# Classing the output columns of the band matrices modulo seven instead of eight

## The diff under test

The 32 output columns are put into seven classes (column modulo 7) where they were in eight. With a kernel seven wide every input column reaches exactly one output column of each class. A block has seven spread products; the first three banks hold two classes each and the fourth one class. Classes 0 to 3 have five output columns and classes 4 to 6 have four, so that the banks have 10, 10, 8 and 4 copies where they had 8 each. The order of fills and copies, and the engine of each bank, stay.

```diff
-NEAR = 8
-FILLS = NEAR // 2
+NEAR = KS
+FILLS = (NEAR + 1) // 2
...
         def band_columns(par, f):
 
-            for u in range(2):
+            for u in range(min(2, NEAR - 2 * f)):
                 src = SPREAD[f][:, u * CB * SLOTS:(u + 1) * CB * SLOTS].rearrange("p (t r c) -> p t c r", r=ROWS, c=CB)
                 for wo in range(2 * f + u, W, NEAR):
...
                     pe.wait_ge(band_out[f], k)
-                for u in range(2):
+                for u in range(min(2, NEAR - 2 * f)):
                     n = 2 * f + u
                     ins = T.matmul(SPREAD[f][:, u * CB * SLOTS:(u + 1) * CB * SLOTS], spread[:, n * P:(n + 1) * P],
```

## The computation

```python
x = x + attention(group_norm(x))                  # qkv, softmax over 32x32 heads, projection
weight = codebook[idx] * signs                    # (256, 7, 7), one 7x7 kernel per channel
y = conv(group_norm(x), weight, padding=3, feature_group_count=256)
x = x + y + bias
```

## The kernel as it stood

| what | value |
|---|---|
| three runs | 507.63, 509.27, 510.01 us (median 509.27) |
| profiled execution: its own time | 506.93 us |
| profiled execution: span in the profile | 505.1 us |
| TensorE matmuls busy | 460.6 us (91%) |
| VectorE busy | 422.0 us (84%) |
| ScalarE busy | 335.3 us (66%) |
| copies out of the spread banks on ScalarE (line 552) | 488, 153.6 us busy, 530 ns each |
| mean granted TensorE clock | 0.987 of full speed |

### One profiled run, no edit

How to read it: one execution, slowest core, us unless ns; L and a number is a source line. 1 busy time by engine, 2 the same in 40 slices (tenths; PEclk the granted TensorE clock), 3 DMA queues, 4 the chain that set the end, 5 groups by cost and what they waited for, 6 DMA issues and landing times.

```text
span 505.1 us, 10092 instructions
## 1 busy us (share of the span) xinstructions
PE 460.6 (91%) x3162; PEld 397.3 (79%) x3162; DVE 422.0 (84%) x1102; ACT 335.3 (66%) x824; POOL 171.7 (34%) x181
## 2 busy tenths in 40 slices
PE   2849989989889988989999999989999999999995
PEld 2637768767766766776687788989999999999994
DVE  4787888878877887887898656799999999999894
ACT  1345756775676567567766466778888888788850
POOL 4210143234314323431443336606153333426020
PEclk9978999999999999999999999999999999999998
DMA  7643574446545544654444000244436172543445
GB/s 225 196 85 57 142 169 84 126 125 134 117 125 127 96 117 122 136 113 125 126 84 80 5 17 23 56 114 117 124 104 179 59 217 79 151 112 116 115 133 138
DMA packets 115339, 57.74 MB, mean 114 GB/s; under 512 B 74546, under 2 KB 109054, under 8 KB 115294
## 3 DMA queue, kind: packets, MB, share of 16 engines
q1 hardware_dynamic: 115308, 57.37, 45.3%
HBM read 24.69 MB, written 17.05 MB: 83 GB/s over the span
## 4 chain that ended last, share of the span: by engine, by line
PE 40%; DVE 22%; issue 15%; POOL 10%; ACT 6%; DMA 3%; SPq 2%; DVEq 0%; POOLq 0%; ACTq 0%
PE bank L1073 11%; PE bank L1075 10%; PE bank L1074 10%; POOL band L453 5%; PE bank L979 3%; POOL columns_room L430 3%; DVE bn L690 3%; DVE band L734 3%; ACT band L534 3%; PE bank L924 2%; DVE bias L798 2%; DVE squares L718 1%; DVE nt_room L853 1%; DVE yT L897 1%; ACT band L552 1%
## 5 line engine op out<-in xcount | busy, mean ns | idle before, releaser
L552 ACT ACTIVATE band<-bank,edge 128x192 f32<-128x192 f32 x488 | 153.6, 530 | 31.8 <-PE bank L1075 26.4
L1073 PE MATMUL bank<-yT,band 128*128 (+1 forms) x512 | 104.2, 285 | 1.3 <-DVE nt_room L895 1.3
L504 POOL TENSOR_TENSOR yT<-yT,soft_room 128x2048 f32 (+3 forms) x20 | 67.6, 3391 | 104.4 <-DMA soft_room<-shift_rows 103.7
L453 POOL TENSOR_TENSOR band<-band 128x1024 f32<-128x1024 f32 (+2 forms) x45 | 61.7, 1372 | 111.0 <-DVE band L734 94.2
L1075 PE MATMUL bank<-yT,band 128*128 (+1 forms) x512 | 99.1, 275 | 0.0
L1074 PE MATMUL bank<-yT,band 128*128 (+1 forms) x512 | 95.7, 269 | 0.0
L979 PE MATMUL bank<-nt_room,yT 128*128 128x256 f32 x384 | 86.8, 380 | 0.0
L1073 PEld LDWEIGHTS bank<-yT,band 128*128 128x128 f32 x512 | 77.6, 192 | 3.2 <-issue 1.7
L979 PEld LDWEIGHTS bank<-nt_room,yT 128*128 128x128 f32 x384 | 72.2, 190 | 9.2
L1074 PEld LDWEIGHTS bank<-yT,band 128*128 128x128 f32 x512 | 77.8, 192 | 0.0
L1075 PEld LDWEIGHTS bank<-yT,band 128*128 128x128 f32 x512 | 77.8, 192 | 0.0
(11 more groups left out here) (113 smaller groups left out, 643.7 us busy)
## 6 DMA issues: line engine op xcount, KB each, us to landing
out<-yT SPq DMA_DIRECT2D x15, 1024.0 KB, 5.8
yT<-in_x SPq DMA_DIRECT2D x11, 1024.0 KB, 5.4
band<-in_x SPq DMA_DIRECT2D x4, 1024.0 KB, 5.4
weights<-table_rows SPq DMA_DIRECT2D x16, 256.0 KB, 3.3
soft_room<-shift_rows SPq DMA_DIRECT2D x16, 128.0 KB, 6.1
yT<-in_x SPq DMA_DIRECT2D x2, 512.0 KB, 4.2
out<-yT SPq DMA_DIRECT2D x2, 512.0 KB, 3.8
band<-band SPq DMA_TRANSPOSE x30, 4.3
```

The lines of the kernel that those rows point to most:

```text
L453: ins = pool.tensor_tensor(sq[u][:, :, 0:half_rows], sq[u][:, :, 0:half_rows], sq[u][:, :, half_rows:2 * half_rows], ALU.add)
L504: return pool.tensor_tensor(own, own, shifts[:, u, chans, images].rearrange("p c b -> p b c").unsqueeze(3) .to_broadcast([P, images.stop - ...
L552: ins = nc.scalar.activation(dst, src, ACT.Copy, scale=keep)
L1073: T.matmul(dst[:, c, :, :], band[:, par, CB + ch, :], src, start=True, stop=False)
```

## On the chip

The edit cost 1.7% of the run time.

The changed kernel takes 516.85 us (median of 4 runs, 516.63 to 517.57), the kernel before took 508.45 us (4 runs, 507.2 to 510.01: the three shown above and one more). The ratio is 1.0166 with a 95% interval from 1.0132 to 1.0200: slower by 6.7 to 10.2 us.

A forecast was written before the change was run, and what follows sets the result against it. TensorE was taken to set the convolution's pace, its first fill waiting for ScalarE's bank 0 copies. 12 x 0.60 = 7.2 us plus about 0.6 us at the changeover, about +8 on 509.3, gave 517.3 us, range 514.3 to 519.6.

The forecast's parts named there:

- The wait for the first bank ended last already, by a hair, and two more copies would move it by 0.61 us.: At a block's first fill, TensorE already waits for ScalarE's bank 0 copies in 11 blocks; two more copies add 0.61 us.
- The second refill comes 0.07 us later, the third and fourth are free.: Ten copies need 3.07 us against 3.00 between fills, +0.07 us; later fills wait less than TensorE's own work.
- The removed product (one of eight spread products) gives back 0.085 us a block.: In TensorE's order two spread products take 0.17 us, so dropping one saves 0.085 us a block.
- So 0.60 us a block, 12 blocks.: Per block +0.61 + 0.07 - 0.085 = +0.60 us; thirteen blocks have fills, 11 the wait: about 12 x 0.60 = 7.2 us.
- The changeover from the attention to the convolution costs 0.6 us, by two more copies on ScalarE.: At the changeover ScalarE copies banks 0 and 2, 18 copies where there were 16, adding about 0.6 us.
- the 8 us of the sum: Whole kernel: 7.2 us from the blocks and about 0.6 us at the changeover, together about +8 us.

## Afterwards

### Why the prediction was right, and where a step of it missed

The main cause of the slowdown is a wait of TensorE for ScalarE: the first refill of a spread bank, early in a block, must wait until all copies out of that bank are done, and the change made those copies ten where they were eight. In the trace the refill starts 3.35 us after the first copy, 2.73 before, and a block takes 12.49 us in place of 11.73; over the twelve blocks after the opening this is 9.13 us. Two runs show that it is this wait. With the same seven classes, but the bank of four copies taken first, the kernel took 503.95 us; with the banks left as the change has them, but the refills one or no channel pair later, it took 504.00 us. In both no wait for the copies is left, and both are faster than the kernel before (507.13 us in the runs beside them).

Point by point:

- *The wait for the first bank ended last already, by a hair, and two more copies would move it by 0.61 us.* Right: it moved by 0.62 us. That ScalarE was idle for 1.7 us of a block was no reserve, because its start hangs on the end of TensorE's block.
- *The second refill comes 0.07 us later, the third and fourth are free.* Right in part. The second refill came 3.03 us after the first, 3.00 before, so at this place it was 0.03 us. The third refill waited for no copies, but it came 2.97 us after the second, 2.86 before: the matmuls next to a refill that had to wait follow it at a wider distance, and this 0.11 us had no term in the sum. The fourth refill still came 2.86 us after the third.
- *The removed product (one of eight spread products) gives back 0.085 us a block.* This step missed. In the changed kernel the product stood behind the signal that lets ScalarE start and ahead of the wait for the first bank, and whatever TensorE saves there it waits longer. With the eighth product put back and all else as in the changed kernel, a block took 12.51 us, not 12.57, and the wait was 0.64 us in place of 0.71. The product was worth something only where the wait was gone: with the bank of four copies first, the interval behind the refill with one product was 2.77 us, where the others were 2.86.
- *So 0.60 us a block, 12 blocks.* Measured were 0.76 us: 0.62 + 0.03 + 0.11, with nothing to take off. The count of 12 came out, for a reason that the prediction did not have: in the changed kernel all 13 blocks with refills have the wait, but in the first of them TensorE waited later for VectorE anyway, and that wait fell from 1.29 to 0.68 us, so that this block took only 0.04 us more.
- *The changeover from the attention to the convolution costs 0.6 us, by two more copies on ScalarE.* The stretch from ScalarE's first copy out of a spread bank to the start of its copies during block 1 grew by 0.58 us. The rows of ScalarE show where it began: its next work, a copy of attention results (line 570), starts 3.04 us after the first copy, 2.43 before. But the number of copies does not set it alone: ScalarE's copies for the first two blocks together are 40 in both kernels (18 and 22, before 16 and 24), and with the bank of four copies first, where it makes 14 for the first block, the stretch was 22.73 us, still more than the 22.45 before. No run took this step apart from the rest.

```profile
303.25 0.69 ACT L570 ACTIVATE yT<-bank 128x512 f32<-128x512 f32 x1
```

```profile
304.82 0.70 ACT L570 ACTIVATE yT<-bank 128x512 f32<-128x512 f32 x1
```

The first row is of the kernel before (first copy at 300.82), the second of the changed one (301.78).

The forecast was 517.3 us and the kernel took 516.85. That it came so close is in part luck. The effect by the traces, 9.75 us, is larger than the 8 us of the sum; against that, the forecast had started from 509.27 us, and the kernel before had a median of 508.45 us with a fourth run, and of 507.13 us in the eight runs beside the experiments.

### What to carry to other kernels

When two engines pass a buffer back and forth, draw the loop and find the wait that ends last at each handover; an engine with idle time can still set the pace, if its start hangs on the other one. Uneven shares then want the small one first, where the other engine needs it soonest. A saving counts only if it lies between the last release and the next one: what is saved just ahead of a wait is waited away.

### What the runs showed of the hardware

In these traces a refill that waits costs TensorE about 0.15 us more than the wait itself. In the changed kernel, weights and matmuls of a refill that had to wait start at the same moment:

```profile
416.50 0.11 PEld L924 LDWEIGHTS bank<-taps,weights 96*128 96x128 bf16 x2 [0.89 <-issue]
416.50 0.34 PE L924 MATMUL bank<-taps,weights 96*128 x2 [0.71 <-ACT band L552]
...
416.75 0.48 PE L1073 MATMUL bank<-yT,band 128*128 x2
417.07 0.37 PE L1074 MATMUL bank<-yT,band 128*128 x2
```

In the kernel before, at a refill that did not wait, the weights led:

```profile
412.70 0.21 PEld L924 LDWEIGHTS bank<-taps,weights 96*128 96x128 bf16 x2
412.81 0.33 PE L924 MATMUL bank<-taps,weights 96*128 x2
...
412.98 0.41 PE L1073 MATMUL bank<-yT,band 128*128 x2
413.23 0.37 PE L1074 MATMUL bank<-yT,band 128*128 x2
```

There the weight load started 0.11 us ahead of its matmul (412.70 and 412.81), and the next matmul came 0.17 us after the refill, where it is 0.25 us here. The following one comes another 0.32 us later, against 0.25 (412.98 and 413.23). Together that is 0.15 us for one refill that waits. The first refill of a block paid it in the kernel before as well (its next matmuls came 0.23 and another 0.32 us later), so what the change added is the share of the second refill.

The Trainium skill says on the page "TensorE: Matmul & The Clock Gate", in the section "Step-by-step: what each phase is for", that TensorE pulls weight loads ahead of matmuls that are still under way, while matmuls stay in order. The trace agrees, with the 0.11 us of lead where nothing waits; that the lost lead is all of the 0.15 us is an inference, which no run here took apart.
